# First graph layer: message sums in PSUM, one long scan a chunk, and the degree count moved beside the adjacency's scatters

## The chip, the cores and the metric

The kernel runs on one core of one Trainium2 chip. The metric is the device time of one launch in microseconds (us). Four compute engines take part, each with its own instruction stream: TensorE (PE, with its weight loads as PEld), VectorE (DVE), ScalarE (ACT) and GpSimd (POOL); SyncE (SP) issues DMAs. They meet only through semaphores. SBUF is the on-chip memory of 128 partitions, PSUM the smaller one that TensorE writes to and that VectorE and ScalarE can read and write.

## What is computed

Four layers of a graph network, each followed by a residual and a layer norm, over 12500 nodes with 32 features and 200000 edges that are sorted by target. The change lies in the first layer:

```python
src = node_irreps[edge_index[0]]
feats = {0: src[:, :M][:, :, None], 1: src[:, M:].reshape(E, M, 3)}
sh = {0: sh0, 1: sh1, 2: sh2}              # edge_weight1, edge_attr_3, edge_attr_5
for idx, (le, ln, lo) in enumerate(COMBOS):      # six combinations
    base = jnp.einsum('ijk,ei,emj->emk', CG[le, ln, lo], sh[le], feats[ln])
    msg[lo] = msg[lo] + jnp.einsum('io,eik->eok', W[idx], base)
agg0 = jax.ops.segment_sum(msg[0].reshape(E, M), tgt, num_segments=N)
agg1 = jax.ops.segment_sum(msg[1].reshape(E, 3 * M), tgt, num_segments=N)
...
x = _layernorm(x + _L0_gnn_ref(x, edge_index, edge_weight1, edge_attr_3, edge_attr_5, L0_gnn_W), axis=-1)
```

The second layer needs the in-degree of every node, and a later layer needs the hidden units `relu(emb @ W1)` of every edge and the unit vectors of `edge_attr_3`; the first layer's stage prepares these on the side.

## The kernel before

Edges lie 128 partitions x 1568 columns (`T`). `l0_table` writes, for each node, 112 numbers (the node's features times each weight matrix) to `table_l0`. `l0_pass` then walks the columns in 28 chunks of 56 (`CH`), two buffers (`b`) in turn, all engines side by side:

- SP loads the chunk's indices and attributes, 7 MB of zeros go to the adjacency (`adj`), and the edge embeddings to `emb_s` (L786 to L798).
- POOL issues 56 indirect DMAs (L814, recorded at the helper's line L197), each of which gathers one row of 112 numbers for 128 edges into `rows[b]` (`g_l` in the trace). Each is an instruction of POOL that makes the descriptors. After the 28 chunks it issues 1568 indirect scatters of one byte each into `adj` (L818).
- DVE makes, per chunk: four pairs of one-hot tables of the target's low and high digits (`lo1`, `hi1`, L837) for the degree count; two shifted comparisons for the adjacency's multiplicities (`count_shift`, L766 to L769); small tables `bm` (L854 to L867); the unit vectors (L869, L870); the products and sums of the message (L876 to L896, sums in `msg` in SBUF); and 32 running sums along the edges, one per feature (`scans`, L203), which restart where the target changes (`same`).
- PE multiplies the embeddings with W1, 56 small products a chunk (L959), and adds the one-hot tables up in `p_cnt` (L965); ACT applies relu and the square roots and stores `msg`, `hidden` and `unit`.

When the last chunk is summed, DVE makes the adjacency's addresses (`cell`, L904 to L909) and signals `keys_made`, which POOL's scatters wait for. Then the node degrees are read from `p_cnt` and turned into row positions (L913 to L941), while the scatters run. The stage ends with a barrier of all engines; nothing of the next stage starts before the last scatter has landed. A gather for chunk c needs `rows[b]`, which chunk c-2 used; `loaded[b]` and `stored[b]` carry that order.

`chain` (L50) makes a `link`: each linked DVE instruction is waited for before the next.

Of the kernel before, what the change touches and what calls it, by code (L numbers as in the profile page):

```python
# [18 lines left out]
F32 = mybir.dt.float32  # L19
# [43 lines left out]
def gnn_kernel(nc, x, src, dst, emb_t, attr3, attr5, edge_w, edge_w1, l0_w, lam, cheb_w, cheb_b,  # L63
# [25 lines left out]
    with top:  # L89
# [554 lines left out]
        def l0_table():  # L644
            R3 = 1.0 / math.sqrt(3.0)
            R6 = 1.0 / math.sqrt(6.0)
            with ExitStack() as st:
# [5 lines left out]
                with nc.Block() as block:  # L653
                    @block.sync
                    def _(sp):
                        sp.wait_ge(s_vdone, at(s_vdone, 1))
                        with nc.allow_non_contiguous_dma(reason="weights of a few hundred bytes"):
                            n = 0
                            for col, k in ((0, 0), (8, 2)):
                                sp.dma_start(wb[0:M, col:col + M], l0_w[k]).then_inc(s_in, 16)  # L660
                                n += 16
                            for col, k in ((16, 1), (40, 3), (64, 4), (88, 5)):
# [39 lines left out]
        def l0_pass(lo_f, hi_f, iota_b):  # L702
# [3 lines left out]
            assert CS * SUBS == CH  # L706
# [3 lines left out]
            with ExitStack() as st:  # L710
# [5 lines left out]
                msg = [sb(f"msg_l0{b}", [P, CH, D]) for b in range(2)]  # L716
# [3 lines left out]
                bm = sb("bm", [P, CH, 3, 3])  # L720
                tmp = sb("tmp", [P, CH, M, 3])
# [6 lines left out]
                lo1 = [sb(f"lo1_{b}", [P, CS, P], BF16) for b in range(2)]  # L728
                hi1 = [sb(f"hi1_{b}", [P, CS, NJ], BF16) for b in range(2)]
                cnt = sb("cnt", [P, NJ])  # L730
                cum = sb("cum", [P, 4, NJ])
                w1_s = sb("w1_s", [10, 16])
                emb_s = [sb(f"emb_s{b}", [10, CS * P]) for b in range(2)]
                hid = [sb(f"hid{b}", [P, CH, 16]) for b in range(2)]
                p_cnt = st.enter_context(nc.psum_tensor("p_cnt", [P, 512], F32))
                p_cum = st.enter_context(nc.psum_tensor("p_cum", [P, 2, NJ], F32))
                p_h = [st.enter_context(nc.psum_tensor(f"p_h{b}", [P, 512], F32)) for b in range(2)]
# [5 lines left out]
                h_out = [signal(f"h_out{b}") for b in range(2)]  # L743
# [4 lines left out]
                unit_out = [signal(f"unit_out{b}") for b in range(2)]  # L748
                z = scanned_rows.rearrange("(p t) f -> p t f", p=P)
                zero_dest = start_rows.rearrange("(p t) f -> p (t f)", p=P)  # L750
                LINKS = 34
# [7 lines left out]
                src_i = rows[0][:, :, 0:28].bitcast(I32)  # L759
                excess = rows[1][:, :, 0:28]  # L760
                worth_u = worth[:].bitcast(U8)

                def count_shift(link, k):
# [5 lines left out]
                    return nc.vector.tensor_tensor(repeat, repeat, equal[:, bass.ds(GRP - k, T)], ALU.add)  # L769
                with nc.Block() as block:  # L770
                    @block.sync
                    def _(sp):
                        sp.dma_start(w1_s[:], w1).then_inc(w1_in, 16)
                        for b in range(2):
                            sp.sem_inc(stored[b], 16)
                            sp.sem_inc(unit_out[b], 16)
                        sp.wait_ge(s_pool, at(s_pool, 1))
# [3 lines left out]
                        with sp.Fori(0, T // CH // 2) as i:  # L781
                            for b in range(2):
# [3 lines left out]
                                sp.wait_ge(stored[b], at(stored[b], 16 * (i + 1)))  # L786
# [4 lines left out]
                                sp.dma_start(s0[b][:], edge_w1[:, ts]).then_inc(loaded[b], 16)  # L791

                                sp.dma_start(zero_dest[:, bass.ds(c * CH * D, CH * D)], zeros[:]).then_inc(zero_out, 16)
                                sp.dma_start(adj_fill[:, bass.ds(c, 1)].rearrange("p c a n -> p (c a) n"), blank).then_inc(adj_zero, 16)
                                for u in range(SUBS):

                                    sp.wait_ge(h_made, c * SUBS + u + 1)
                                    sp.dma_start(emb_s[u % 2][:], emb_t[:, bass.ds((c * CH + u * CS) * P, CS * P)]).then_inc(h_in[u % 2], 16)  # L798
                        sp.wait_ge(keys_made, 1)
                        sp.dma_start(src_i, src_rows.rearrange("p (h s) -> p h s", s=SUB)).then_inc(s_in, 16)  # L800
                        sp.wait_ge(zero_out, 16 * (T // CH + 2))

                    @block.gpsimd
                    def _(pool):
                        nc.gpsimd.memset(zeros[:], 0.0).then_inc(s_pool, 1)
# [3 lines left out]
                        with pool.Fori(0, T // CH // 2) as i:  # L809
# [15 lines left out]
                    def _(v):  # L825
                        V = nc.vector
                        V.memset(tail[:], 0.0).then_inc(s_v, 1)
                        v.sem_inc(one_hot, 1)
                        with v.Fori(0, T // CH // 2) as i:
                            for b in range(2):  # L830
                                c = 2 * i + b

                                for u in range(SUBS):

                                    v.wait_ge(counted, 1 + c * SUBS + u)
                                    for buf, half, n in ((lo1[u % 2], lo_f, P), (hi1[u % 2], hi_f, NJ)):
                                        last = nc.vector.tensor_tensor(  # L837
                                            buf[:], iota_b[:, 0:n].rearrange("p (a n) -> p a n", a=1).to_broadcast([P, CS, n]),
                                            half[:, bass.ds(c * CH + u * CS, CS)].rearrange("p (t a) -> p t a", a=1).to_broadcast([P, CS, n]), ALU.is_equal)
                                    last.then_inc(one_hot, 1)  # L840
                                start = at(s_v, 1) + (2 * i + b) * LINKS
                                link, count = chain(v, s_v, start)
                                v.wait_ge(s_v, start)
                                v.wait_ge(loaded[b], at(loaded[b], 64 * (i + 1)))
                                V = nc.vector
# [1454 lines left out]
```

## Time and profile before

| | |
|---|---|
| median of 3 runs | 14548.34 us (14545.2 to 14559.66) |
| profiled execution | 14554.12 us |
| its span, first to last instruction | 14552.4 us |
| busy in the span | PE 51%, DVE 38%, ACT 13%, POOL 53% |
| gathers of the first layer | 1568, 1995.7 us busy |
| scatters into the adjacency | 1568, 1542.5 us busy |

A row of grouped instructions reads: line, engine, operation, output<-inputs, shapes, count | busy us in all, mean ns of one | idle us of that engine just before them, with what ended the waits. A row of the timeline reads: start in us from the span's start, duration in us, engine, line, operation, operands, and in brackets the engine's idle time just before it. "issue" is time in which the engine waited for nothing that the profile shows. Lines are those of the kernel before.

### The profile page before, as it was taken

The page shows a single profiled execution, that of the slowest core. Times are in us where ns is not written, and L with a number is a line of the kernel's source. Part 1 is how long each engine was busy: PE and PEld are TensorE (multiplying, and loading weights), DVE is VectorE, ACT ScalarE, POOL GpSimd, SP SyncE. Part 2 cuts the span into 40 slices and gives each one's busy share as a digit, 9 for nine tenths or more (in the row PEclk, how much of TensorE's full clock was granted, in tenths as well). Part 3 has the DMA queues.
Part 4 walks back from the last instruction along what each step waited for, and adds up shares of the span by engine and source line. Part 5 has one row for each costly group of instructions (what it writes and reads, how often), then busy time and mean ns, then how long its engine had stood idle before and what let it go on. Part 6 is the DMA issues. An engine that isn't in the chain of part 4 may idle for free. (4 is left out here: it accounts for less than half of the span.)

```text
span 14552.4 us, 124157 instructions
## 1 busy us (share of the span) xinstructions
PE 7430.5 (51%) x45884; PEld 5054.8 (35%) x45884; DVE 5539.1 (38%) x8377; ACT 1908.5 (13%) x2218; POOL 7783.2 (53%) x7345
## 2 busy tenths in 40 slices
PE   2333333000000599989998000000099999999598
PEld 2333333000000244444444000000077777777444
DVE  5666666300000101010101233333188888888601
ACT  0000000000000000000000111121134444444100
POOL 4888787677777411111110777776665555554320
PEclk6555555555555799989998555555599999999799
DMA  3444444000000487868784211111111111111186
GB/s 136 151 153 154 154 149 148 20 0 0 0 0 0 176 294 267 294 218 295 267 296 173 42 39 39 39 40 35 24 28 31 37 31 31 32 36 29 41 300 246
DMA packets 514129, 1617.62 MB, mean 111 GB/s; under 512 B 232892, under 2 KB 314996, under 8 KB 422484
## 3 DMA queue, kind: packets, MB, share of 16 engines
q1 hardware_dynamic: 257652, 1346.32, 25.6%
q0 software_dynamic: 234368, 154.18, 5.1%
q10 hardware_dynamic: 21600, 110.00, 1.9%
q8 instruction: 361, 5.91, 0.2%
q14 instruction: 148, 1.21, 0.0%
HBM read 1262.50 MB, written 352.41 MB: 111 GB/s over the span
## 5 line engine op out<-in xcount | busy, mean ns | idle before, releaser
L197 POOL DMA_INDIRECT z_l<-table,idx_l x1568 | 1689.8, 1078 | 1307.7 <-DMA dir_p<-unit 813.2
L197 POOL DMA_INDIRECT g_l<-table_l,idx_l x1568 | 1995.7, 1273 | 507.4 <-issue 500.0
L1857 PE MATMUL p_r<-prod_k,ident 128*128 128x128 f32 x12544 | 1756.6, 284 | 181.8 <-DVE prod_k L2117 178.2
L818 POOL DMA_INDIRECT adj<-worth,sq x1568 | 1542.5, 984 | 555.3 <-issue 510.2
L197 POOL DMA_INDIRECT g_gat<-table,idx_gat x1568 | 1479.4, 943 | 512.6 <-issue 498.0
L1857 PEld LDWEIGHTS p_r<-prod_k,ident 128*128 128x128 f32 x12544 | 1610.8, 196 | 253.0 <-DVE prod_k L2117 219.8
L959 PE MATMUL p_h<-w_s,emb_s 10*128 10x16 f32 x3136 | 678.6, 369 | 1524.1 <-ACT hid L985 1239.1
L959 PEld LDWEIGHTS p_h<-w_s,emb_s 10*128 10x128 f32 x3136 | 672.8, 327 | 1532.9 <-ACT hid L985 1242.0
L363 PE MATMUL pc_l<-spread,cross_lo 128*128 128x448 f32 x28 | 25.2, 1019 | 2236.0 <-DVE spread L367 2071.2
L1493 PE MATMUL pr<-diag,ones 128*128 128x256 f32 x2 | 1.2, 714 | 2109.0 <-DVE diag L1511 2109.0
L2117 DVE TENSOR_TENSOR prod_k<-p_t,h_l 128x512 f32<-128x512 f32 x1568 | 1063.3, 678 | 0.0
L2116 DVE TENSOR_TENSOR prod<-p_t,h_l 128x256 f32<-128x256 f32 x1568 | 652.2, 416 | 436.9 <-PE p_t L1849 419.4
L363 PEld LDWEIGHTS pc_l<-spread,cross_lo 128*128 128x128 f32 x28 | 7.4, 315 | 2251.6 <-DVE spread L367 2071.7
L367 DVE TENSOR_TENSOR spread<-cross_hi,tail 128x3136 f32<-128x3136 f32 x2 | 6.9, 3426 | 2049.4 <-PEq L770 2042.1
L1493 PEld LDWEIGHTS pr<-diag,ones 128*128 128x128 f32 x2 | 0.5, 310 | 2109.3 <-DVE diag L1511 2109.3
L550 PE MATMUL acc_cheb0a<-cells_cheb0a,parts_cheb0a 128*128 128x512 fp8e3 x3136 | 671.3, 376 | 50.1 <-DMA cells_cheb0a<-adj 50.1
L550 PE MATMUL acc_l<-cells_l,parts_l 128*128 128x512 fp8e3 x3136 | 670.8, 376 | 48.3 <-DMA cells_l<-adj 48.3
L550 PE MATMUL acc_cheb0b<-cells_cheb0b,parts_cheb0b 128*128 128x512 fp8e3 x3136 | 672.3, 377 | 33.0 <-DMA cells_cheb0b<-adj 33.0
L550 PE MATMUL acc_cheb1b<-cells_cheb1b,parts_cheb1b 128*128 128x512 fp8e3 x3136 | 671.1, 376 | 33.0 <-DMA cells_cheb1b<-adj 33.0
L550 PE MATMUL acc_cheb1a<-cells_cheb1a,parts_cheb1a 128*128 128x512 fp8e3 x3136 | 672.2, 377 | 11.2 <-DMA cells_cheb1a<-adj 11.2
L550 PEld LDWEIGHTS acc_cheb0a<-cells_cheb0a,parts_cheb0a 128*128 128x128 bf16 x3136 | 307.3, 98 | 411.7 <-DMA cells_cheb0a<-adj 51.4
L550 PEld LDWEIGHTS acc_l<-cells_l,parts_l 128*128 128x128 bf16 x3136 | 307.2, 98 | 409.6 <-DMA cells_l<-adj 49.7
(515 smaller groups left out, 13188.7 us busy)
## 6 DMA issues: line engine op xcount, KB each, us to landing
adj<-zeros SPq DMA_DIRECT2D x28, 7056.0 KB, 25.3
cells_cheb0a<-adj SPq DMA_DIRECT2D x140, 1344.0 KB
cells_cheb0b<-adj SPq DMA_DIRECT2D x140, 1344.0 KB
cells_cheb1a<-adj SPq DMA_DIRECT2D x140, 1344.0 KB
cells_cheb1b<-adj SPq DMA_DIRECT2D x140, 1344.0 KB
cells_l<-adj SPq DMA_DIRECT2D x140, 1344.0 KB
gat_rows<-prod_gat ACTq DMA_DIRECT2D x28, 952.0 KB, 3.8
start_rows<-zeros SPq DMA_DIRECT2D x28, 896.0 KB, 4.1
```

The source lines that it names most:

```text
L197: return pool.indirect_dma_start(out=dest, out_offset=None, in_=table_ap, in_offset=bass.IndirectOffsetOnAxis(ap=index, axis=0))
L363: nc.tensor.matmul(banks[k % 2][:, 0:JB * n], cross_lo[:], spread[:, k * JB * n:(k + 1) * JB * n], start=True, stop=True).then_inc(s_pe, 1)
L367: nc.vector.tensor_tensor(spread[:, 0:NJ * n].rearrange("p (j f) -> p j f", f=n), cross_hi[:].rearrange("p (j a) -> p j a", a=1).to_broadc ...
L550: last = nc.tensor.matmul(acc[r % 2][:, a:e], parts[:, j, :], cells[n % SLOTS][:, i * w + a:i * w + e], start=(j == 0), stop=(j == NJ - 1))
L818: pool.indirect_dma_start(out=adj, out_offset=bass.IndirectOffsetOnAxis(ap=cell[:, t:t + 1], axis=0), in_=worth_u[:, t:t + 1], in_offset=N ...
L959: last = nc.tensor.matmul(p_h[u % 2][:, 16 * t:16 * t + 16], emb_s[u % 2][:, t * P:(t + 1) * P], w1_s[:], start=True, stop=True)
L1493: nc.tensor.matmul(pr[:].rearrange("p a q -> p (a q)"), ones[:], diag[:].rearrange("p a q -> p (a q)"), start=True, stop=True).then_inc(s_ ...
L1857: last = nc.tensor.matmul(p_r[:], ident[:], prod_k[q % 2][:, :, :, k].rearrange("p g t w -> p (g t) w"), start=(k == 0), stop=(k == 15))
L2116: V.tensor_tensor(prod[q % 2][:, :, t].rearrange("p g w k -> p g (w k)"), all_banks[:, KM:3 * KM], h_w, ALU.mult)
L2117: V.tensor_tensor(prod_k[q % 2][:, :, t], all_banks[:, 3 * KM:7 * KM], h_k, ALU.mult).then_inc(t_used, 1)
```

## The change

Message sums: the products now read the edge's attributes from PSUM (`s_p`, `v_p`, `bm`, copied there by ACT in `prepare_products`) and add up in PSUM (`acc`). ACT copies the sums out, turned to feature-major (`zf`), and expands `same` to a mask for all 32 features; DVE sums each chunk with one scan of 1792 elements, one chunk later; ACT turns the result back (`msg`) and stores it. The one-hot tables of the degree count leave the chunk's loop and follow the last chunk, one table of digits being read from PSUM (`iota_p`). PE's embedding products are stacked by eight (7 a chunk).

```diff
+                s_p = p_sv[:, 0:CH]
+                v_p = p_sv[:, CH:4 * CH].rearrange("p (t k) -> p t k", k=3)
+                iota_p = p_sv[:, 4 * CH:4 * CH + P]
...
                     def _(sp):
-                        sp.dma_start(w1_s[:], w1).then_inc(w1_in, 16)
...
                         sp.wait_ge(s_pool, at(s_pool, 1))
+                        for k in range(STACK):
+                            sp.dma_start(wd[10 * k:10 * k + 10, 16 * k:16 * k + 16], w1).then_inc(w1_in, 16)
...
-                                sp.wait_ge(stored[b], at(stored[b], 16 * (i + 1)))
+                                sp.wait_ge(row_used, c + 1)
...
                     def _(v):
+                        def scan(link, c):
+                            v.wait_ge(turned_l0, c + 1)
+                            v.wait_ge(mask_l0, c + 1)
+                            link(V.scalar_tensor_tensor(zf[:, :, 0], tail[:, 0:D], same0[:], zf[:, :, 0], ALU.mult, ALU.add))
+                            flat = zf[:].rearrange("p f t -> p (f t)")
+                            link(V.tensor_tensor_scan(flat, mask[:].rearrange("p f t -> p (f t)"), flat, 0.0, ALU.mult, ALU.add))
+                            V.tensor_copy(tail[:, 0:D], zf[:, :, CH - 1]).then_inc(summed_l0, 1)
+                        def products(link, c, b, times):
...
+                            link(V.tensor_tensor(terms[0], w3, v_k, ALU.mult))
+                            link(V.tensor_reduce(scalar_sum[:], terms[0], AX.X, ALU.add))
...
+                            link(V.tensor_tensor(acc_edge, g[:, :, 0:D], s_p.rearrange("p (t a) -> p t a", a=1).to_broadcast([P, CH, D]), ALU.mult))
...
+                            for j in range(3):
...
+                                add(terms[(j + 1) % 2])
...
+                            v.sem_inc(acc_made, 1)
+                            v.sem_inc(row_used, 1)
+                            v.sem_inc(prep_free, 1)
...
+                            v.wait_ge(prep_made, c + 1)
...
+                            link(count_shift(link, 2 * c + 1))
+                            link(count_shift(link, 2 * c + 2))
+                            if not first:
+                                scan(link, c - 1)
...
-                                for u in range(SUBS):
-
-                                    v.wait_ge(counted, 1 + c * SUBS + u)
-                                    for buf, half, n in ((lo1[u % 2], lo_f, P), (hi1[u % 2], hi_f, NJ)):
...
-                                link(scans(V, msg[b], same[:, bass.ds((2 * i + b) * CH, CH)], tail, D))
...
                         v.wait_ge(keys_made, 1)
+                        scan(link, n_chunks - 1)
+                        with v.Fori(0, n) as i:
...
+                                    v.wait_ge(counted, 1 + c * SUBS + u)
+                                    for buf, half, m in ((lo1[u], lo_f, P), (hi1[u], hi_f, NJ)):
...
                     def _(act):
+                        def prepare_products(c, b, times):
+                            act.wait_ge(loaded[b], at(loaded[b], 64 * (times + 1)))
+                            act.wait_ge(prep_free, c + 1)
...
+                            A_.activation(s_p, s0[b][:], ACT.Copy)
+                            A_.activation(v_p, a3[b][:], ACT.Copy)
...
+                            act.wait_ge(acc_made, c + 1)
+                            A_.activation(zf[:], acc_edge.rearrange("p t f -> p f t"), ACT.Copy).then_inc(turned_l0, 1)
```

How the rows move on DVE, the engine that POOL's gathers share the time with. In front of a chunk's shifted comparisons stood, in the kernel before, the one-hot tables (the last two of the chunk's four pairs shown; ISA and REGISTER_ALU are waits and counters):

```order
L837 TENSOR_TENSOR lo_0<-iota_b,lo_f 128x1792
L837 REGISTER_ALU
L837 TENSOR_TENSOR hi_0<-iota_b,hi_f 128x1372
L835 REGISTER_ALU
L837 ISA
L837 TENSOR_TENSOR lo_1<-iota_b,lo_f 128x1792
L837 REGISTER_ALU
L837 TENSOR_TENSOR hi_1<-iota_b,hi_f 128x1372
L843 ISA
L844 ISA
L766 ISA
L766 TENSOR_TENSOR agg<-spread 128x1624
```

At the same place of the changed kernel (second chunk) stand one small table, the comparisons (L793 to L796 now) and the long scan of the chunk before (`zf_l<-mask_l,zf_l`):

```order
L905 SCALAR_TENSOR_TENSOR p_bm<-a_1,ends_y 128x56x2
L793 TENSOR_TENSOR agg<-spread 128x1624
L795 TENSOR_TENSOR agg<-agg 128x1568
L796 TENSOR_TENSOR agg<-agg 128x1568
L793 TENSOR_TENSOR agg<-spread 128x1624
L795 TENSOR_TENSOR agg<-agg 128x1568
L796 TENSOR_TENSOR agg<-agg 128x1568
L862 SCALAR_TENSOR_TENSOR zf_l<-tail,same_l,zf_l 128x32
L864 SCALAR_TENSOR_TENSOR zf_l<-mask_l,zf_l 128x1792
L865 COPY tail<-zf_l 128x32
L914 TENSOR_TENSOR squares<-a_1 128x168
```

The scan is printed as SCALAR_TENSOR_TENSOR here. The one-hot tables are gone from the chunk, and 32 scans of 56 elements have become one of 1792.

The products of a chunk in the changed kernel have one input in PSUM (`p_sv`, `p_bm`, `acc_l`) wherever they have two inputs:

```order
L878 TENSOR_TENSOR term<-g_l,p_sv 128x1344
L879 TENSOR_REDUCE scalar_sum<-term 128x448
L880 TENSOR_TENSOR term<-g_l,p_sv 128x1344
L881 TENSOR_TENSOR acc_l<-g_l,p_sv 128x1792
L882 TENSOR_TENSOR acc_l<-acc_l,scalar_sum 128x56x8
L876 TENSOR_TENSOR acc_l<-acc_l,term 128x56x24
L885 TENSOR_TENSOR term<-g_l,p_bm 128x1344
L876 TENSOR_TENSOR acc_l<-acc_l,term 128x56x24
```

Before, both inputs of these (L876 to L896) were in SBUF. The three pairs of L885 and L876 are followed by two rounds of three products of 448 elements and one sum.

Behind the addresses (L941 and L942 now, L908 and L909 before), where the scatters start, the changed kernel's DVE has the last scan and then the one-hot loop, which runs 14 times with eight pairs each:

```order
L941 TENSOR_SCALAR sq<-sq 128x1568
L942 TENSOR_SCALAR sq<-sq 128x1568
L862 SCALAR_TENSOR_TENSOR zf_l<-tail,same_l,zf_l 128x32
L864 SCALAR_TENSOR_TENSOR zf_l<-mask_l,zf_l 128x1792
L865 COPY tail<-zf_l 128x32
L945 UNCONDITIONAL_BRANCH
L945 ISA
L953 ISA
L953 TENSOR_TENSOR lo_0<-p_sv,lo_f 128x1792
L953 REGISTER_ALU
L953 TENSOR_TENSOR hi_0<-p_sv,hi_f 128x1372
```

Before, L913 to L941 (row positions) came directly behind the addresses; they now follow the loop.

## Rows read from the trace of the kernel before

**Rows 1.** Groups of instructions by line and form, first layer's stage.
```profile
L197 POOL DMA_INDIRECT g_l<-table_l,idx_l x1568 | 1995.7, 1273 | 507.4 <-issue 500.0 <-DMA s<-in_edge_w 7.4
L818 POOL DMA_INDIRECT adj<-worth,sq x1568 | 1542.5, 984 | 555.3 <-issue 510.2 <-DVE sq L909 45.1
L876 DVE TENSOR_TENSOR tmp<-g_l,a 128x1344 f32<-128x1344 f32 x28 | 44.0, 1573 | 540.1 <-DMA g_l<-table_l,idx_l 540.1
L837 DVE TENSOR_TENSOR lo<-iota_b,lo_f 128x1792 bf16<-128x1792 bf16 x112 | 226.4, 2021 | 292.7 <-PE p_cnt L965 284.1 <-issue 5.6 <-PE p_cnt L948 2.3
L837 DVE TENSOR_TENSOR hi<-iota_b,hi_f 128x1372 bf16<-128x1372 bf16 x112 | 176.9, 1580 | 0.0
```

**Rows 2.** Timeline, one chunk of the first layer: DVE's steps and POOL's gathers.
```profile
998.91 2.28 POOL L197 DMA_INDIRECT g_l<-table_l,idx_l  x1 [0.30 <-issue]
...
1006.42 1.46 POOL L197 DMA_INDIRECT g_l<-table_l,idx_l  x1 [0.31 <-issue]
...
1015.63 0.94 POOL L197 DMA_INDIRECT g_l<-table_l,idx_l  x1 [0.30 <-issue]
...
1035.61 0.94 POOL L197 DMA_INDIRECT g_l<-table_l,idx_l  x1 [0.30 <-issue]
...
1038.59 0.94 POOL L197 DMA_INDIRECT g_l<-table_l,idx_l  x1 [2.05 <-issue]
...
1041.09 1.27 POOL L197 DMA_INDIRECT g_l<-table_l,idx_l  x1 [0.30 <-issue]
...
1065.47 7.37 DVE L203 TENSOR_TENSOR_SCAN msg_l<-same,tail,msg_l 128x56 f32<-128x56 f32 x32
1066.46 1.06 POOL L197 DMA_INDIRECT g_l<-table_l,idx_l  x1 [0.31 <-issue]
1067.83 5.82 POOL L197 DMA_INDIRECT g_l<-table_l,idx_l  x1 [0.30 <-issue]
...
1073.95 2.38 POOL L197 DMA_INDIRECT g_l<-table_l,idx_l  x1 [0.30 <-issue]
```

**Rows 3.** Groups, attention stage, where `p_a` and `p_b` are in PSUM.
```profile
L197 POOL DMA_INDIRECT g_gat<-table,idx_gat x1568 | 1479.4, 943 | 512.6 <-issue 498.0 <-DMA idx_gat<-src_rows 14.5
L1359 DVE TENSOR_TENSOR x_gat<-p_b,g_gat 128x1792 f32<-128x1792 f32 x28 | 56.7, 2024 | 1009.4 <-DMA g_gat<-table,idx_gat 1009.4
L1418 ACT ACTIVATE zf_gat<-starts_gat 128x1792 f32<-128x1792 f32 x28 | 90.2, 3221 | 0.3 <-DMA starts_gat<-start_rows 0.3
```

**Rows 4.** Timeline, attention stage: a product with one input in PSUM, a gather beside it.
```profile
9040.43 3.47 DVE L1377 TENSOR_TENSOR prodf_gat<-g_gat,p_a 128x1792 f32<-128x1792 f32 x1 [1.95 <-ACT decay L1439]
9041.21 0.94 POOL L197 DMA_INDIRECT g_gat<-table,idx_gat  x1 [0.30 <-issue]
```

**Rows 5.** Timeline, third layer: a scan with both inputs in SBUF, and a reduction.
```profile
10895.09 2.02 DVE L2066 TENSOR_TENSOR_SCAN zf<-mask_l,zf 128x896 f32<-128x896 f32 x1
10896.01 1.86 POOL L197 DMA_INDIRECT z_l<-table,idx_l  x1 [0.30 <-issue]
...
10897.95 1.21 DVE L2122 TENSOR_REDUCE sq<-prod 128x64 f32<-128x1024 f32 x1
10898.18 0.94 POOL L197 DMA_INDIRECT z_l<-table,idx_l  x1 [0.30 <-issue]
```

**Rows 6.** Timeline, last gather to first scatter.
```profile
2645.48 0.94 POOL L197 DMA_INDIRECT g_l<-table_l,idx_l  x1 [0.30 <-issue]
2647.93 1.56 DVE L876 TENSOR_TENSOR tmp<-g_l,a 128x1344 f32<-128x1344 f32 x1 [19.37 <-DMA g_l<-table_l,idx_l]
...
2684.16 0.57 DVE L904 TENSOR_SCALAR agg<-agg 128x1568 bf16<-128x1568 bf16 x1
...
2691.55 1.02 POOL L818 DMA_INDIRECT adj<-worth,sq  x1 [45.13 <-DVE sq L909]
```

**Rows 7.** Timeline, start of the stage.
```profile
142.89 0.82 SPq L780 DMA_DIRECT2D ov_rows<-zeros  x2
...
150.65 1.16 POOL L197 DMA_INDIRECT g_l<-table_l,idx_l  x1 [7.39 <-DMA s<-in_edge_w]
```

More of the change, by code:

```diff
@@ L705, in l0_pass @@
             CS = CH // SUBS
-            assert CS * SUBS == CH
+            STACK = 8
+            TILES = CH // STACK
+            HALVES = ((0, 4), (4, 3))
+            assert CS * SUBS == CH and STACK * TILES == CH and STACK * 10 <= P and sum(n for _, n in HALVES) == TILES
             gathered = gather_signals("l0")
@@ new lines, in one_chunk @@
+                        def one_chunk(c, b, times, first=False, second=False, after=None):
+                            act.wait_ge(h_out, 16 * (c + 1))
+                            hid_tiles = hid[:].rearrange("p (j g) k -> p g j k", g=TILES)
+                            for u, (g0, m) in enumerate(HALVES):
+                                act.wait_ge(h_made, 2 * c + u + 5)
+                                for j in range(2):
+                                    half = slice(j * STACK // 2, (j + 1) * STACK // 2)
+                                    last = A_.activation(hid_tiles[:, g0:g0 + m, half, :],
+                                                         p_h[:, 0:m * P].rearrange("p (g j k) -> p g j k", j=STACK, k=16)[:, :, half, :], ACT.Relu)
+                                last.then_inc(h_free, 1)
+                            act.wait_ge(h_free, 2 * c + 3)
+                            act.dma_start(hidden[:, bass.ds(c * CH, CH), :], hid[:]).then_inc(h_out, 16)
+                            act.wait_ge(len_made, c + 1)
+                            A_.activation(length[:], length[:], ACT.Sqrt).then_inc(len_root, 1)
+                            if not first:
+                                messages(c - 1, first=second)
+                            line = same[:, bass.ds(c * CH + 1, CH - 1)].rearrange("p (f t) -> p f t", f=1).to_broadcast([P, D, CH - 1])
+                            A_.activation(mask[:, :, 1:CH], line, ACT.Copy)
+                            A_.activation(same0[:], same[:, bass.ds(c * CH, 1)], ACT.Copy).then_inc(mask_l0, 1)
+                            if after is not None:
+                                prepare_products(c + 1, *after)
+                            else:
+                                act.wait_ge(prep_free, c + 2)
+                            act.dma_start(unit[:, bass.ds(c, 1)].rearrange("p c k t -> p (c k) t"), direction[b][:]).then_inc(unit_out[b], 16)
+                            act.wait_ge(acc_made, c + 1)
+                            A_.activation(zf[:], acc_edge.rearrange("p t f -> p f t"), ACT.Copy).then_inc(turned_l0, 1)
@@ new lines, in _ @@
+                        act.sem_inc(h_free, 1)
+                        act.sem_inc(h_out, 16)
+                        prepare_products(0, 0, 0)
+                        one_chunk(0, 0, 0, first=True, after=(1, 0))
+                        one_chunk(1, 1, 0, second=True, after=(0, 1))
+                        with act.Fori(1, n - 1) as i:
+                            one_chunk(2 * i, 0, i, after=(1, i))
+                            one_chunk(2 * i + 1, 1, i, after=(0, i + 1))
+                        one_chunk(n_chunks - 2, 0, n - 1, after=(1, n - 1))
```

292 lines of the change are left out of this document (153 added, 139 removed).

## The prediction

> **What bounds the kernel now.** I read the groups by line first, for the first layer's stage. POOL's 1568 gathers are 1995.7 us busy and 507.4 us idle, and almost all of that idle time is "issue", its own pause of 0.30 us between two [rows 1, 2]. So POOL never waits for data there after the start. DVE does: 540.1 us ahead of its first product L876 for the rows that POOL gathers [rows 1]. POOL bounds the chunk loop and then the scatters, which are 1542.5 us busy [rows 1]; DVE, PE, ACT and the loads of the loop lie beside it.
>
> Then the timeline of one chunk [rows 2], for what a gather takes. Where DVE waits, sixteen gathers start between 1015.63 and 1035.61: 1.249 us each, 0.94 plus the pause. Beside DVE's work they are longer, and the starts give the price of each part of a chunk:
> - two pairs of one-hot tables (998.91 to 1006.42): four gathers in 7.51 us instead of 5.00, 2.5 lost; there are two such pieces in a chunk, so 5.0;
> - the shifted comparisons and the small tables (1006.42 to 1015.63): five in 9.21 instead of 6.25, 3.0 lost;
> - the products (1041.09 to 1066.46): sixteen in 25.37 instead of 19.98, 5.4 lost;
> - the 32 scans, 7.37 us of DVE (1066.46 to 1073.95): two in 7.49 instead of 2.50, 5.0 lost; one gather stands for 5.82 us.
>
> That is 18.4 us a chunk, 515 us for 28. The whole agrees: from the first gather (150.65) [rows 7] to the end of the last (2646.42) [rows 6] are 2495.8 us; 1568 x 1.249 is 1958.4, and the 13 times that POOL's loop jumps back cost 1.75 each (2.05 idle instead of 0.30 at 1038.59) [rows 2], 22.8. 514.6 us remain. This held time is what the change can touch.
>
> What holds a gather? In the attention stage, where one input of DVE's two-input operations is in PSUM, the 1568 gathers mean 943 ns [rows 3], and one inside a product of 3.47 us takes 0.94 [rows 4]. In the third layer a scan with mask and data in SBUF does hold one: started 0.92 us after the scan, it takes 1.86 and ends 0.76 after the scan's end, while one inside a reduction, which has a single input, takes 0.94 [rows 5]. So in this trace it is the operation with two inputs in SBUF that holds a gather, to about its own end.
>
> **The change, part by part.** The sum is made against the profiled execution, 14554.1 us, which is 5.8 above the median, 0.04%.
>
> *Products.* All two-input products and sums now read one input from PSUM, and the reduction has one input. By rows 3 to 5 they hold nothing: 28 x 5.4 = 151 us gained. Lower bound nothing (below, a rival). No row shows DVE adding up into PSUM; I take it to cost the same, since an input in PSUM does (1792 elements: 2.024 us with PSUM, 2.021 without) [rows 1, 3]. That matters for the drain alone. The Trainium skill (VectorE: DVE Perf Modes, the section on the TRN2 errata) states a larger fixed cost for a PSUM source, 120 against 58 cycles at 0.96 GHz. As an estimate from that page, 20 operations would make the drain 1.3 us longer; the two rows just named show none of it.
>
> *One-hot tables out of the loop:* 28 x 5.0 = 140 us gained there. They come back beside the scatters: 112 x (2.02 + 1.58) = 403 us of DVE [rows 1] under some 2050 us of scatters, so DVE's own time is hidden five times over; without that cover it would be 403 us on the path. One input is in PSUM now, so by rows 3 and 4 no scatter is held: cost 0; upper bound the 140 us that they cost the gathers.
>
> *Scans.* One scan of 1792 elements is twice that of rows 5, 4.0 us instead of 7.37. But both its inputs, `mask` and `zf`, are in SBUF, so it still holds. In rows 5, 2.02 us of scan cost the gather 0.92, 1.1 less than its length: 2.9 for 4.0 us. The most is all of it, with the small operation ahead of it 4.3. I take 3.1, near the row: 27 x 3.1 = 84 instead of 28 x 5.0 = 140; 56 gained. The 28th lies beside the scatters and costs 3.1 there. The Trainium skill (SBUF: State Buffer, section "Who interferes with whom") calls this an exclusive lock of the shared port pair for the whole instruction. By it a scan could cost its full 4.0 us, 24 us more than my sum; the held gather of rows 5 agrees with a lock until the end, and what the row takes off is only the time before that gather came.
>
> *Comparisons* stay as they are; of the small tables one operation stays on DVE. I leave 2.9 of the 3.0: 28 x 0.1 = 3 gained.
>
> So the held time falls from 515 to 28 x 2.9 + 84 = 165, and the loop from 2495.8 to 2146: **350 us**, 76.7 a chunk instead of 89.1.
>
> *Does POOL stay the bound?* DVE waits 19.3 us a chunk for rows (540.1/28) and 10.5 for PE's count (292.7/28) [rows 1]. It loses 14.4 us of tables and 3.3 of scans, and the period shrinks by 12.4: 19.3 + 10.5 + 14.4 + 3.3 - 12.4, some 35 us of slack. The new waits come out of that. DVE waits for `prep_made`, eight copies by ACT behind the products, and queued behind it are the comparisons, which nobody waits for, and the scan. The scan waits for ACT's turn of the sums, 3.2 us by the like of L1418 [rows 3]; DVE does its comparisons meanwhile. `rows[b]` comes free when the products end, with most of the next chunk's gathers (70 us) still to come, so the eight embedding DMAs in place of four, ahead of the fill in SP's queue, at 0.41 each [rows 7], delay nothing.
>
> *Drain.* Between last gather and first scatter POOL waits 45.1: 1.5 to the first product, 36.2 of products and scans, 7.4 for the addresses [rows 6]. The last scan now follows the addresses. Products: twelve of 1344 elements at 1.60 with their gap [rows 6], one of 1792 at 2.06 and seven of 448 at about 0.7 (an estimate from those two lengths), 26. New drain 1.5 + 26 + 7.4 = 35: 10 gained.
>
> *Start.* Seven more DMAs for W1, now ahead of the first loads and not before POOL's memset: 8 x 0.41 [rows 7], and a small memset, 3.5 lost.
>
> Sum: 350 + 10 - 3.5 - 3.1 = 353; 14554 - 353 = **14200**, 2.4% faster. Its own range: scans from 2.9 to 4.3 (-5 to +32), the rest of the held time and the start some 30 either way: 14165 to 14250.
>
> **Rivals.**
> 1. The products still hold the gathers, because the rule of rows 3 to 5 does not carry over to sums written in PSUM: 151 us come back, 14350. For it: no row of that kind. Against: the reads from PSUM of rows 3 and 4 hold nothing. 8 in 100.
> 2. The one-hot tables hold the scatters as they held the gathers: 140 us come back, 14340. For it: scatters too are made on POOL from indices in SBUF. Against: their input in PSUM, rows 4. 8 in 100; with the first together (14490) 2 in 100.
> 3. Slower: DVE's chain takes the place of POOL. With 35 us of slack the chain is about 42 us a chunk; to be slower than before it must pass 89, which it does if the 26 us of products become 73, 2.8 times. Rows 4 have a product of 1792 elements with PSUM at 3.47 us, 1.7 times the 2.02 of the same size: that would be 45 us, still hidden. At 85 us the period would be 101, the loop 28 x 101 = 2828, and the kernel 14880. 4 in 100.
> 4. The handoffs between DVE, ACT and SP let POOL wait for `loaded[b]` some microseconds a chunk: 5 us x 28 give 14340. Nothing in rows 1 speaks for it, POOL having waited only at the start. 6 in 100.
>
> **How the numbers follow.** The forecast has 72 in 100, and its number is the predicted time. To leave out no more than 2 in 10, the range reaches from the lower end of its own range to rivals 1, 2 and 4: 14160 to 14355. A measurement of this kernel can tell about 0.2%, 29 us, from no change: all but rival 3 are faster by more, so faster 0.94, and I leave 0.02 for no change and 0.04 for slower.
>
> **What would show it.** Gathers of the first layer: mean 1273 ns falls to about 1050, busy time to some 1650 us; none longer than 1.0 us beside the products; one of 3 to 5 us a chunk beside the long scan; the comparisons' gathers as in rows 2. DVE still waits for gathered rows ahead of its first product, 20 us or more a chunk. Scatters keep 984 ns and the one-hot tables run beside them; the drain is near 35 us. Wrong would be gathers of 1.27 beside the products (rival 1), scatters of 1.2 us or more for the first 400 us (rival 2), POOL idle by `loaded` (rivals 3 and 4).

## The result, and the profile after

The changed kernel takes 14197.1 us (median of 8 runs, 14186.4 to 14202.2) against 14551.6 for the kernel before (8 runs): ratio 0.9755, 95% interval 0.9745 to 0.9766, so 354.5 us faster. 14200 was forecast. Its profiled execution has a span of 14198.7 us.

The groups by line of the first layer and of the scatters (busy us, mean ns of one | idle time ahead of them), beside [rows 1]:

```profile
L197 POOL DMA_INDIRECT g_l<-table_l,idx_l x1568 | 1648.7, 1051 | 510.6 <-issue 500.2 <-DMA s<-in_edge_w 10.4
L847 POOL DMA_INDIRECT adj<-worth,sq x1568 | 1546.3, 986 | 546.0 <-issue 509.9 <-DVE sq L942 36.0
L878 DVE TENSOR_TENSOR term<-g_l,p_sv 128x1344 f32<-128x1344 f32 x28 | 43.5, 1554 | 994.7 <-DMA g_l<-table_l,idx_l 994.7
```

Gathers fell from 1273 to 1051 ns, and their pauses ("issue") did not change; scatters went from 984 to 986. DVE's wait ahead of the first product rose from 540.1 to 994.7 us, 35.5 us for each of 28 chunks: POOL sets the pace more than ever.

The timeline of a chunk (start, length in us), beside [rows 2]:

```profile
998.56 1.55 DVE L878 TENSOR_TENSOR term<-g_l,p_sv 128x1344 f32<-128x1344 f32 x1 [35.09 <-DMA g_l<-table_l,idx_l]
998.59 0.94 POOL L197 DMA_INDIRECT g_l<-table_l,idx_l  x1 [0.30 <-issue]
...
1026.07 0.95 POOL L197 DMA_INDIRECT g_l<-table_l,idx_l  x1 [0.30 <-issue]
1026.90 1.85 DVE L793 TENSOR_TENSOR agg<-spread 128x1624 bf16<-128x1624 f32 x1 [0.16 <-DVE p_bm L905]
1027.32 2.25 POOL L197 DMA_INDIRECT g_l<-table_l,idx_l  x1 [0.30 <-issue]
...
1033.77 1.59 POOL L197 DMA_INDIRECT g_l<-table_l,idx_l  x1 [0.30 <-issue]
1034.89 3.89 DVE L864 TENSOR_TENSOR_SCAN zf_l<-mask_l,zf_l 128x1792 f32<-128x1792 f32 x1
1035.67 3.87 POOL L197 DMA_INDIRECT g_l<-table_l,idx_l  x1 [0.30 <-issue]
1039.84 0.94 POOL L197 DMA_INDIRECT g_l<-table_l,idx_l  x1 [0.30 <-issue]
...
1074.83 1.55 DVE L878 TENSOR_TENSOR term<-g_l,p_sv 128x1344 f32<-128x1344 f32 x1 [33.90 <-DMA g_l<-table_l,idx_l]
```

Beside the products, from 998.59 to 1026.07, 22 gathers start 1.249 us apart: none is held. Beside the comparisons four, starting from 1027.32 to 1033.77, take 8.35 us instead of 5.00, and the one that meets the long scan takes 3.87: its period is 4.17, so 2.92 us are lost. The chunk lasts 76.3 us (998.56 to 1074.83).

Start, drain and the first scatter, beside [rows 6, 7]:

```profile
155.00 1.16 POOL L197 DMA_INDIRECT g_l<-table_l,idx_l  x1 [10.41 <-DMA s<-in_edge_w]
...
2302.91 0.94 POOL L197 DMA_INDIRECT g_l<-table_l,idx_l  x1 [0.30 <-issue]
2305.48 1.55 DVE L878 TENSOR_TENSOR term<-g_l,p_sv 128x1344 f32<-128x1344 f32 x1 [33.94 <-DMA g_l<-table_l,idx_l]
...
2339.30 3.89 DVE L864 TENSOR_TENSOR_SCAN zf_l<-mask_l,zf_l 128x1792 f32<-128x1792 f32 x1
2339.90 4.11 POOL L847 DMA_INDIRECT adj<-worth,sq  x1 [36.05 <-DVE sq L942]
```

The loop, from its first gather to the end of the last (2303.86), is 2148.9 us where it was 2495.8. The drain is 36.05 us where it was 45.13.

### The profile page after: what moved, and what is told of

Same layout as the page of the kernel before. It is cut to its first block and busy times, and to the rows that moved or that the text cites. A ratio compares the mean times of both kernels' runs of the same rounds, so it can differ in the third digit from the quotient of the medians.

```text
span 14198.7 us, 117996 instructions
## 1 busy us (share of the span) xinstructions
PE 6851.5 (48%) x43140; PEld 4457.0 (31%) x43140; DVE 5346.3 (38%) x7120; ACT 2102.2 (15%) x2527; POOL 7440.3 (52%) x7346
## 5 line engine op out<-in xcount | busy, mean ns | idle before, releaser
L197 POOL DMA_INDIRECT g_l<-table_l,idx_l x1568 | 1648.7, 1051 | 510.6 <-issue 500.2
L1003 PE MATMUL p_h<-wd,emb_s 80*128 80x128 f32 x392 | 104.1, 444 | 2008.1 <-ACT hid L1057 1844.2
L1003 PEld LDWEIGHTS p_h<-wd,emb_s 80*128 80x128 f32 x392 | 87.8, 327 | 2024.3 <-ACT hid L1057 1852.5
L1447 DVE TENSOR_TENSOR x_gat<-p_b,g_gat 128x1792 f32<-128x1792 f32 x28 | 56.7, 2025 | 1009.8 <-DMA g_gat<-table,idx_gat 1009.8
```

What stands on the lines that cost most here:

```text
L197: return pool.indirect_dma_start(out=dest, out_offset=None, in_=table_ap, in_offset=bass.IndirectOffsetOnAxis(ap=index, axis=0))
L1003: last = nc.tensor.matmul(p_h[:, g * P:(g + 1) * P], emb_s[b][:, (g0 + g) * P:(g0 + g + 1) * P], wd[:], start=True, stop=True)
L1447: V.tensor_tensor(x[:], by_edge, rows[b][:], ALU.add).then_inc(added, 1)
```

## The experiments

All are edits of the changed kernel unless said otherwise; none leaves out a part of the computation. Three theories ran through them: **A**, an operation of VectorE (DVE) with two inputs in SBUF holds a gather or scatter of POOL to its end, and one with an input in PSUM does not; **B**, something else freed the gathers (the move of the one-hots, fewer or longer operations); **C**, it is a matter of how busy DVE is. Each gain or loss in a launch's time is read beside the stage's own in the trace: what lies behind the last scatter, which neither the change nor an edit alters, takes 9790 to 9814 us in the profiled executions, so some 10 us of a launch can come from there.

**One-hots: the move or PSUM?** Three runs. First, digits from SBUF, in the new place:

```diff
-    buf[:], iota_p[:, 0:m]...
+    buf[:], iota_b[:, 0:m]...
```

> The changed kernel with one operand put back: the one-hots, still beside the adjacency's scatters, read their digits from the SBUF copy instead of from PSUM. Theory (a gather or scatter issued while VectorE runs an operation with two inputs in SBUF ends only after that operation): the hold of the one-hots moves with them to the scatters. The kernel before lost about 5.0 us per chunk to them, 28 x 5.0 = 140 us, so 14197 + 140 = about 14335 us (14300 to 14370), all of it in the scatters' stage: 2056 us becomes about 2195, the scatters' mean rises from 0.99 to about 1.06 to 1.08 us, and single scatters of 1.9 us stand beside the one-hots of 2.0 us. Rival 1 (leaving the loop of gathers is what freed the one-hots, PSUM is not needed, as scatters are not held the way gathers are): 14190 to 14205 us and no scatter over 1.3 us but the first. Rival 2 (the one-hots set the scatters' stage through VectorE's own time): no longer than 112 x 3.6 = 403 us of 2056, so excluded unless VectorE becomes slower.

Measured 14298.1 us, 101 more than the changed kernel; the size was missed, 138 had been expected. The scatters' stage is 2151.4 us, 95 more. Its timeline:

```profile
2399.08 2.01 DVE L953 TENSOR_TENSOR lo<-iota_b,lo_f 128x1792 bf16<-128x1792 bf16 x1
2400.32 1.63 POOL L847 DMA_INDIRECT adj<-worth,sq  x1 [0.31 <-issue]
2401.01 1.57 DVE L953 TENSOR_TENSOR hi<-iota_b,hi_f 128x1372 bf16<-128x1372 bf16 x1
2402.25 1.19 POOL L847 DMA_INDIRECT adj<-worth,sq  x1 [0.30 <-issue]
2402.51 2.01 DVE L953 TENSOR_TENSOR lo<-iota_b,lo_f 128x1792 bf16<-128x1792 bf16 x1
```

Beside the one-hots every scatter is held, one to each operation: two pass in the 3.43 us of a pair (2399.08 to 2402.51), where 2.66 would at the 1.288 us that they take undisturbed. 0.66 x 1.288 x 112 pairs = 95 us. In the old loop a pair was as long:

```profile
998.34 2.02 DVE L837 TENSOR_TENSOR lo<-iota_b,lo_f 128x1792 bf16<-128x1792 bf16 x1 [8.05 <-PE p_cnt L965]
1001.78 2.02 DVE L837 TENSOR_TENSOR lo<-iota_b,lo_f 128x1792 bf16<-128x1792 bf16 x1
```

But there DVE's wait for PE's count (8.05 us here) broke the pairs into rows of two, and the first gather of each row came to it free and lost most: 2.28 and the pause of 0.30 instead of 1.249 [rows 2], so 1.33 of the 2.5 us of two pairs. The long row pays that entry once. So theory A holds, and the price belongs to the row of operations, not to the one-hots.

Second, the reverse, one-hots back in the loop of gathers with digits in PSUM:

```diff
+    for u in range(SUBS):              # in one_chunk, ahead of products(...)
+        v.wait_ge(counted, 1 + c * SUBS + u)
+        ... buf[:], iota_p[:, 0:m]... ALU.is_equal
+        last.then_inc(one_hot, 1)
```

> The changed kernel with the one-hots back in the first layer's loop of gathers, digits read from PSUM as in the changed kernel, TensorE's counting interleaved with its products of the hidden rows. Theory: the move to the scatters' stage is worth nothing by itself, only the reading from PSUM is. VectorE gets 4 x 3.6 = 14.4 us more a chunk where it waits 35.5 us a chunk for gathers, and holds no gather: 14190 to 14205 us, loop of gathers 2149 us as in the changed kernel, the wait ahead of the first product falls from 995 to about 590 us. Rival (the move is what pays: one-hots beside gathers cost them, whatever they read): about 140 us more, 14335 us, with gathers of 1.8 us beside the one-hots.

```profile
L197 POOL DMA_INDIRECT g_l<-table_l,idx_l x1568 | 1647.4, 1051 | 511.3 <-issue 501.1 <-DMA s<-in_edge_w 10.1
L878 DVE TENSOR_TENSOR term<-g_l,p_sv 128x1344 f32<-128x1344 f32 x28 | 43.5, 1554 | 602.0 <-DMA g_l<-table_l,idx_l 602.0
```

Measured 14208.7 us (14205.5 to 14210.9), 0.1% over the changed kernel and 4 us over the expected range; but the loop is 2148.6 us, the gathers' mean the same 1051 ns, and the last scatter ends at 4395.3 us where it ended at 4396.1, so the excess lies behind the stage. The move by itself is worth nothing. Third, the kernel before with that one edit, digits copied once to PSUM:

```diff
+    V.tensor_copy(iota_p, iota_f[:]).then_inc(iota_done, 1)
-    buf[:], iota_b[:, 0:n]...
+    buf[:], iota_p[:, 0:n]...
```

> The kernel before with a single edit: the one-hots in its loop read their digits from a copy in PSUM, made once. Theory: of the 515 us that gathers are held in it, the one-hots' 2 x 2.5 us a chunk, 28 x 5.0 = 140 us, come back: 14552 - 135 = about 14415 us (14400 to 14440). Together with the run that puts the one-hots back in the changed kernel's loop this says whether PSUM or the move paid. Rival (the gathers freed from the one-hots are held by the next operations instead, or TensorE's counting and the loads set the loop): less than 50 us, 14500 us or more.

Measured 14438.1 us (14420.6 to 14440.1) against 14543.7 for the kernel before, timed beside it: 106 us, inside the expected range; in the traces the loop falls from 2495.8 to 2375.1, 121 us. Most of what is missing of the 140 goes to the neighbours: the gathers beside the comparisons, which come next in DVE's row, lose 2.55 us a chunk in the kernel before and 3.18 in this run, 28 x 0.63 = 18 us.

**Products: attributes or sums?** Each half was put back to SBUF. Both kernels have two buffers of one-hots, not four, to make room; the scatters' stage, where these stand, keeps its length (2055.8 and 2055.7 us, against 2056.2).

```diff
-    bm = p_bm[...]; s_p = p_sv[:, 0:CH]; v_p = p_sv[:, CH:4 * CH]...
+    bm = sb("bm_s", [P, CH, 9]); s_p = sb("s_s", [P, CH])[:]; v_p = sb("v_s", [P, CH, 3])[:]
```

> The changed kernel with the edge attributes (the scalar, the vector and the nine matrix entries) in SBUF instead of PSUM, sums still in PSUM; to make room in SBUF the one-hots have two buffers instead of four, in the later stage. So the twelve multiplies of a chunk (1.55 us five times, 2.0 us once, 0.7 us six times, together about 14 us) have two inputs in SBUF, while the sums into PSUM have one. Theory (the place of the two inputs decides): the multiplies hold gathers and the sums do not. The kernel before lost 5.4 us a chunk to about 24 us of such operations, 0.22 us of each us; 14 us of them give 3.1 us, 28 x 3.1 = 88 us, so 14197 + 88 = about 14285 us (14255 to 14325), and the gathers beside the multiply that writes the sums in PSUM (2.0 us) are held though its output is in PSUM. Rival 1 (an operation holds a gather only where its output is in SBUF too): that multiply holds nothing. Rival 2 (one PSUM operand anywhere in the products is worth nothing, since the gathers were held by something else in the old loop): 14190 to 14205 us.

```diff
-    acc_edge = acc[:, 0:CH * D].rearrange("p (t f) -> p t f", f=D)
+    acc_edge = sb("acc_s", [P, CH, D])[:]
```

> The other half: attributes in PSUM as in the changed kernel, the sums of the products in SBUF (and the two buffers for one-hots, as in the run with attributes in SBUF). Now the six additions of 1344 elements (1.56 us each) and the small addition have two inputs in SBUF, about 10 us a chunk, and the multiplies have one. Theory: 10 x 0.22 = 2.2 us a chunk lost, 28 x 2.2 = 62 us, so about 14260 us (14235 to 14295); no gather beside a multiply is over 1.1 us, those beside additions are 1.3 to 2.3 us. This run and the one with attributes in SBUF together should give back about the 151 us that the products lost in the kernel before. Rival (half of the operations is enough to hold nearly every gather of the stretch, as a held one shifts the next into the following operation): each of the two runs alone gives 120 us or more.

Measured 14338.0 us (141 more) and 14324.5 us (127 more). Both expectations of size failed, and the rival of the second is right: either half costs nearly the 151 us at which the whole was priced. The loops are 2287.2 and 2267.4 us, 138 and 119 more than 2148.9. These inputs are float32 in either place, so it is not their type that holds a gather; the one-hots' digits, bf16 in SBUF and float32 in PSUM, had left that open. With the attributes in SBUF the timeline reads (this kernel's lines stand two further on: L878 is the sum, L887 the multiply with the matrix):

```profile
1054.17 2.03 DVE L883 TENSOR_TENSOR acc_l<-g_l,s_s 128x1792 f32<-128x1792 f32 x1
1055.26 1.75 POOL L197 DMA_INDIRECT g_l<-table_l,idx_l  x1 [0.30 <-issue]
...
1058.51 1.56 DVE L887 TENSOR_TENSOR term<-g_l,bm_s 128x1344 f32<-128x1344 f32 x1
1058.57 2.31 POOL L197 DMA_INDIRECT g_l<-table_l,idx_l  x1 [0.30 <-issue]
1060.10 1.57 DVE L878 TENSOR_TENSOR acc_l<-acc_l,term 128x1344 f32<-128x1344 f32 x1
1061.18 0.94 POOL L197 DMA_INDIRECT g_l<-table_l,idx_l  x1 [0.30 <-issue]
1061.70 1.56 DVE L887 TENSOR_TENSOR term<-g_l,bm_s 128x1344 f32<-128x1344 f32 x1
1062.43 1.64 POOL L197 DMA_INDIRECT g_l<-table_l,idx_l  x1 [0.30 <-issue]
```

L883 writes its result into PSUM from two inputs in SBUF, and the gather beside it ends 0.81 us after it (1057.01 and 1056.20): it is the inputs that count, not the output. The multiplies L887 hold, the sums L878 between them don't. But after a free gather of 0.94 the next runs into the following multiply and takes 1.64. So two gathers with their pauses take 3.18 us (from 1061.18: 0.94, 1.64 and twice 0.30), as long as two operations (3.19, from 1058.51 to 1061.70): 1.59 each, as when every operation held. With the sums in SBUF (L877 here) it is the mirror image:

```profile
1052.41 0.94 POOL L197 DMA_INDIRECT g_l<-table_l,idx_l  x1 [0.30 <-issue]
1052.46 1.56 DVE L877 TENSOR_TENSOR acc_s<-acc_s,term 128x1344 f32<-128x1344 f32 x1
...
1055.64 1.56 DVE L877 TENSOR_TENSOR acc_s<-acc_s,term 128x1344 f32<-128x1344 f32 x1
1056.39 1.63 POOL L197 DMA_INDIRECT g_l<-table_l,idx_l  x1 [0.30 <-issue]
```

A gather that began 0.05 us ahead of the sum L877 passes with 0.94; one that comes 0.75 into the next takes 1.63.

**How often must an operation hold?** That gave a sharper theory, put to three runs: gathers keep step with a row of DVE's operations. The base is a run that adds 16 unused products a chunk, one input in PSUM:

```diff
-    LINKS = 32
+    LINKS = 48
+    for _ in range(16):                # in one_chunk, ahead of products(...)
+        link(V.tensor_tensor(terms[0], terms[1], v_p..., ALU.mult))
```

> The changed kernel with 16 more products of 1344 elements in each chunk, ahead of its own, each with one input in SBUF and one in PSUM; their results are overwritten and not used. Theory: VectorE's time does not bound the loop and such operations hold no gather. 16 x 1.6 = 25 us fit into the 35.5 us that VectorE waits for gathers in a chunk: 14190 to 14205 us, and the wait ahead of the first product falls from 995 to about 280 us. Rival (what held the gathers is how busy VectorE is, and the changed kernel gained by having fewer and longer operations): 25 us more at the 0.22 us lost per us of before give 5.6 us a chunk, 157 us, about 14355 us.

```profile
L197 POOL DMA_INDIRECT g_l<-table_l,idx_l x1568 | 1649.4, 1052 | 511.5 <-issue 501.0 <-DMA s<-in_edge_w 10.6
L921 DVE TENSOR_TENSOR term<-term,p_sv 128x1344 f32<-128x1344 f32 x448 | 696.0, 1553 | 15.5
L878 DVE TENSOR_TENSOR term<-g_l,p_sv 128x1344 f32<-128x1344 f32 x28 | 43.5, 1554 | 284.6 <-DMA g_l<-table_l,idx_l 284.6
```

Measured 14208.4 us (14192.4 to 14210.9), 0.1% over the changed kernel and 3 us over the expected range; the last scatter ends at 4396.2 us, as in the changed kernel (4396.1), so here too the excess lies behind the stage: 696 us more of DVE's work cost nothing and lie in the wait ahead of the first product, which falls to 284.6. Theory C is out. Then every one, every second or every fourth of the 16 reads its vector from SBUF:

```diff
+    v_j = (a3[b][:] if j % step == 0 else v_p)...   # step 1, 2, 4
+    link(V.tensor_tensor(terms[0], terms[1], v_j..., ALU.mult))
```

> The changed kernel with the 16 unused products of 1344 elements a chunk, as in the run with more of VectorE's work, but each with both inputs in SBUF. The theory as it stands after the two runs that put back half of the operands: a held gather ends 0.82 us after the end of the operation that holds it, the next begins 0.30 us later and needs 0.94 us where nothing holds it, so in a row of operations that start every 1.59 us the gathers keep step with them, and what a hold costs depends on where in the operation the gather began. With every operation holding, one gather passes per operation: 1.59 instead of 1.25 us, 0.34 us lost each. First one about 0.9, then 15 x 0.34: 6.0 us a chunk, 28 x 6.0 = 168 us, so 14197 + 168 = about 14365 us (14335 to 14385). The rival (a holding operation costs its own 0.34 us, wherever it stands, as the rows of the kernel before suggest) expects 16 x 0.34 x 28 = 154 us, 14351 us: the same here, and it is the next two runs that tell them apart.

> The same 16 products, but only every second one has both inputs in SBUF, the others read one from PSUM. Theory: in 2 x 1.59 = 3.18 us two gathers pass, one free and one held, where 2.54 would undisturbed, so 0.68 us are lost for each holding operation: the gathers still keep step, at 1.59 us each. First about 0.9, then 7 x 0.68: 5.7 us a chunk, 28 x 5.7 = 159 us, about 14356 us (14325 to 14380), as much as with all 16. Rival (0.34 us for each holding operation): half, 77 us, about 14274 us. Second rival (each hold costs what it costs by chance, 0.93 us: 1.55 less half of 1.25): 8 x 0.93 x 28 = 208 us, about 14405 us.

> The same 16 products with only every fourth holding. Theory: a cycle is 4 x 1.59 = 6.35 us; gathers end 0.82, 2.07, 3.31 and 4.56 us after a holding operation's end, and the next begins at 4.87, just after the next holding operation (4.80), and is held to its end: four gathers in 6.35 us, 1.36 us lost for each holding operation. First about 0.9, then 3 x 1.36: 5.0 us a chunk, 28 x 5.0 = 140 us, about 14335 us (14300 to 14365): a quarter of the holding operations costs nearly what all cost. It is close: if the gather begins before the operation by a tenth of a us it passes, and the loss falls to about 3 us a chunk, 14285 us. Rival (0.34 us for each holding operation): 39 us, about 14236 us. Second rival (0.93 us each): 104 us, about 14301 us.

Measured 14383.0, 14359.6 and 14354.0 us, all inside the ranges of the theory: 186, 162 and 157 us more than the changed kernel for 16, 8 and 4 holding operations a chunk. A fixed price of 0.34 us for each holding operation (14351, 14274 and 14236 us) is out, and so is 0.93 for each hold (14405 and 14301 us for the last two). The row of four, one holding and three not:

```profile
1022.52 1.56 DVE L922 TENSOR_TENSOR term<-term,a 128x1344 f32<-128x1344 f32 x1
1022.59 2.30 POOL L197 DMA_INDIRECT g_l<-table_l,idx_l  x1 [0.30 <-issue]
1024.11 4.73 DVE L922 TENSOR_TENSOR term<-term,p_sv 128x1344 f32<-128x1344 f32 x3
1025.20 0.94 POOL L197 DMA_INDIRECT g_l<-table_l,idx_l  x1 [0.30 <-issue]
1026.45 0.95 POOL L197 DMA_INDIRECT g_l<-table_l,idx_l  x1 [0.30 <-issue]
1027.70 0.94 POOL L197 DMA_INDIRECT g_l<-table_l,idx_l  x1 [0.30 <-issue]
1028.88 1.56 DVE L922 TENSOR_TENSOR term<-term,a 128x1344 f32<-128x1344 f32 x1
1028.94 2.31 POOL L197 DMA_INDIRECT g_l<-table_l,idx_l  x1 [0.30 <-issue]
```

The fourth gather after a hold begins 0.06 us after the next holding product and waits for all of it: four gathers in 6.36 us, 1.36 lost. It is close: gathers that began up to 0.04 us after such an operation passed (last section), and this one passing too would have left a loss of about 3 us a chunk by the expectation. The losses in the loop come out as 28 x (1.30 + 15 x 0.34) = 179 (measured 2329.6 - 2148.9 = 181), 28 x (1.30 + 7 x 0.68) = 170 (170) and 28 x (1.30 + 3 x 1.36) = 151 (151). The 1.30 is the first one of a row (2.24 instead of 0.94 with every one holding), which I had put at 0.9:

```profile
1026.06 6.34 DVE L922 TENSOR_TENSOR term<-term,a 128x1344 f32<-128x1344 f32 x4
1026.20 2.24 POOL L197 DMA_INDIRECT g_l<-table_l,idx_l  x1 [0.30 <-issue]
1028.74 1.29 POOL L197 DMA_INDIRECT g_l<-table_l,idx_l  x1 [0.30 <-issue]
```

**What is left to take.** The scan reads the sums in PSUM itself, laid out by feature, and ScalarE's turn falls away:

```diff
-    acc_edge = acc[:, 0:CH * D].rearrange("p (t f) -> p t f", f=D)
+    acc_edge = acc[:, 0:CH * D].rearrange("p (f t) -> p t f", f=D)
-    link(V.tensor_tensor_scan(flat, mask..., flat, 0.0, ALU.mult, ALU.add))
+    link(V.tensor_tensor_scan(flat, mask..., acc[:, 0:CH * D], 0.0, ALU.mult, ALU.add))
```

> The changed kernel with the sums laid out feature by feature in PSUM, so that the long scan of a chunk reads them there itself and writes its result to SBUF; ScalarE's turn from PSUM to SBUF falls away, and the products write PSUM with a stride of 56 elements. The scan then has one input in SBUF (the mask) and one in PSUM. Theory: the gather beside the scan takes 0.94 us instead of 3.87, so 2.93 us a chunk come back, 28 x 2.93 = 82 us, and at the first scatter another 3.1 us: 14197 - 85 = about 14112 us (14095 to 14130). Rival 1 (a scan holds by its kind, not by where its inputs lie): 14190 to 14205 us with gathers of 3.8 us beside the scan as now. Rival 2 (the strided PSUM makes the sums of 1.56 us so slow that VectorE, with 35 us to spare in a chunk, bounds the loop): only if the some 18 us of operations on the sums become three times as long.

Measured 14124.1 us (14118.5 to 14124.9), inside the expected range, ratio to the kernel before 0.9711 (0.9695 to 0.9727), 73 us under the changed kernel; the loop is 80 shorter. So a scan holds by where its inputs lie, not by its kind. Then the comparisons too:

```diff
-    link(tensor_tensor(equal[:, 0:w], key..., key shifted by k, ALU.is_equal))
-    tensor_tensor(later, later, equal[:, GRP:w], ALU.add)
+    link(tensor_copy(acc[:, 0:w], key shifted by k))
+    link(tensor_tensor(acc[:, 0:w], key..., acc[:, 0:w], ALU.is_equal))
+    tensor_tensor(later, later, acc[:, GRP:w], ALU.add)     # repeat likewise
```

> As the run with the scan from PSUM, and the comparisons of keys go through PSUM too: the shifted keys are copied to PSUM (two operations of 1624 elements more a chunk, some 1.6 us each), compared there in place, and the two additions read the outcome from PSUM; the scan stands ahead of the comparisons. Theory: the comparisons and their additions, 2 x (1.59 + 1.70 + 1.59) or so us a chunk, lose about 3.0 us of gathers a chunk in the kernel before and hold none now: 28 x 2.5 to 3.0 = 70 to 84 us under the run with the scan from PSUM, about 14035 us (14020 to 14060); the loop's period falls to about 56 x 1.249 + 0.5 = 70.5 us and the gathers' mean to 0.95 us. Rival 1 (the copy from SBUF to PSUM, with one input, holds gathers in its turn): 2 x 1.6 us a chunk hold about 1 us, and 28 us of the gain are lost, about 14065. Rival 2 (these comparisons were held by their length or place): 14112 as the run with the scan alone.

```profile
L197 POOL DMA_INDIRECT g_l<-table_l,idx_l x1568 | 1480.4, 944 | 511.7 <-issue 501.4 <-DMA s<-in_edge_w 10.3
```

```profile
1032.61 3.88 DVE L864 TENSOR_TENSOR_SCAN zf_l<-mask_l,acc_l 128x1792 f32<-128x1792 f32 x1
1033.30 0.94 POOL L197 DMA_INDIRECT g_l<-table_l,idx_l  x1 [0.30 <-issue]
...
1036.67 1.85 DVE L793 COPY acc_l<-spread 128x1624 f32 x1
1037.04 0.94 POOL L197 DMA_INDIRECT g_l<-table_l,idx_l  x1 [0.31 <-issue]
```

Measured 14036.5 us (14034.5 to 14041.2), ratio 0.9651 (0.9635 to 0.9667): 161 us under the changed kernel, inside the expected range and the fastest of all. The scan L864 lasts as long as before and gathers of 0.94 begin inside it; so they do inside the copy L793 with its single SBUF input. Of the 1568 gathers none but the first (1.16) takes over 1.06 us (mean 944 ns, and 943 in [rows 3]). The loop is 1981.8 us, 514.0 less than before: just the 514.6 that were called held time.

## Why the prediction was right, and where its prices were not

- **The loop** was forecast at 2146 us and took 2148.9; the held time left, 2148.9 - 1958.4 - 22.8 = 167.7, was forecast at 165. Two errors partly cancel: beside the comparisons 3.18 a chunk are lost, not 2.9 (3.35 in the chunk shown), beside the scan 2.92, not 3.1.
- **Drain** 35, measured 36.05; **start** 3.5 later, measured 4.35 (155.00 against 150.65 [rows 7]); **last scan** beside the first scatter 3.1, measured 3.5 in the stage (2056.2 against 2052.7), the scatter itself 4.11. The stage's sum: 346.9 + 9.1 - 4.35 - 3.5 = 348 of the span's 353.7 less, against 353 forecast. The other 5.5 lie behind the last scatter, where the time varies by more than that (9790 to 9814 us); that the launch came within 3 us of 14200 is in part luck.
- **The mechanism**, two inputs in SBUF that hold a gather to about the operation's end, was right and is shown, by inputs put back (101, 141 and 127 us) and by the last long ones taken away (none held). The Trainium skill (SBUF — State Buffer, section "Who interferes with whom") says that two SBUF inputs contend with a GpSimd instruction that reads SBUF, and that at most one does not, outside certain fast modes; here L883, L887 and the copy L793 agree.
- **Cover**: 35 us of slack a chunk were forecast, 35.5 are there, and 25 of them could be filled without effect.
- **Missed terms off the path**: ScalarE's turn was put at 3.2 us and takes 1.64 (L1075, 28 of them 46.0 us); the operations of 448 elements, put at 0.7, take 0.74 and 0.63.
- **The step that failed** is the pricing of the parts by their piece of the timeline: "28 x 5.0 = 140" for one-hots, "28 x 5.4 = 151" for products, and with them what rivals 1 and 2 would have cost. The sum was safe, as all of a piece was taken away at once. But these prices are no shares: half of the products' inputs put back cost 127 or 141 us, not some 75, and the one-hots cost 95 us beside the scatters and gave back 121 in the loop, not 140. What the runs showed in their place is the step that gathers keep with a row of operations. Had the change put only the sums or only the attributes into PSUM, the same working would have forecast half of 151 us where by these loops 13 to 33 were to be had.
- **The whole lock**: by the page of the Trainium skill named above the price of the scan could have been its full length, 4.0. The trace shows a hold until the scan's end and 0.76 us more (1039.54 against 1038.78), but the gather came 0.78 us into the scan and owed its own 0.94 anyway: 2.92.

## What to carry to other kernels

Where POOL issues gathers or scatters one by one and sets the time, look for DVE's operations with two inputs in SBUF beside them, and give each an input in PSUM: one copy or a sum kept there frees POOL, and DVE lost nothing on float32 here (1553 ns against 1558). Do it for a whole row of operations: every second one left in SBUF cost nearly what all of them cost, and so did every fourth, though that hung on a few hundredths of a us. And take the price of a part from the timeline only for taking all of it away; for a half, follow the cycle of holds through the row.

## What the runs showed of the hardware that was not expected

- **Gathers lock to DVE's row.** A held gather ends 0.82 us after the operation that holds it (0.75 after a scan, by the median), the next begins 0.30 later, and with operations every 1.59 us one gather passes per operation whether all, every second or, by a narrow margin, every fourth of them holds.
- **Who begins first passes.** Of the gathers that began within 0.3 us of a holding operation's start, in the two runs with a half put back, those up to 0.04 us after it took 0.94 us, and those from 0.05 us on were held to its end (L887 and L877 above). The Trainium skill (SBUF — State Buffer, section "Who interferes with whom") says that issue order decides who blocks. For the gathers the traces agree; the operation of DVE did not grow where the gather was first (L877 at 1052.46 takes its 1.56 us).
- **Not free for bf16.** The two additions of a comparison take 975 and 969 ns for 1568 elements with both inputs bf16 in SBUF, and 1786 and 1780 with one of them float32 in PSUM; whether the type or the place costs that, no run tells apart. Here it goes into DVE's slack, 3.2 us a chunk.
- **Stride in PSUM is free here.** The sums L876 take 1566 ns with their elements next to each other and 1566 with a stride of 56 (the run with the scan from PSUM).
